# One chunk of h's first products from split parts instead of plain float32

## The edit

The first three chunks of h stay plain, the fourth (chunk 3) is made from split parts; x2's products with chunk 3 stay plain. So ScalarE and VectorE also split chunk 3, ahead of chunk 4. On VectorE the statistics of groups 4 and 5 (`x_halves(4)`, `x_halves(5)`, batch 3), and what follows from them, stand behind later low parts. ScalarE's root of batch 3 moves from behind chunk 6 to behind chunk 7.

```diff
+    PLAIN_H = 3
...
-            nc.scalar.activation(spare[:, 0:1], ln_eps[:], ACT.Sqrt).then_inc(hi_ready, PLAIN)
+            nc.scalar.activation(spare[:, 0:1], ln_eps[:], ACT.Sqrt).then_inc(hi_ready, PLAIN_H)
...
-                if 0 <= g - 2 < PLAIN * PER_CHUNK // TILES:
+                if 0 <= g - 2 < -(-PLAIN_H * PER_CHUNK // TILES):
...
-                         (6, lambda: h_hi_part(3)), (6, lambda: root(3, batch_tiles(3))), (7, lambda: x2_hi_part(4)),
+                         (6, lambda: h_hi_part(3)), (7, lambda: root(3, batch_tiles(3))), (7, lambda: x2_hi_part(4)),
...
-            for c in range(PLAIN, CHUNKS):
-                adj_hi_part(0, c, held=c >= RING + PLAIN)
+            for c in range(PLAIN_H, CHUNKS):
+                adj_hi_part(0, c, held=c >= RING + PLAIN_H)
...
-            work = plan([(4, lambda: x2_lo_part(2)), (4, lambda: h_lo_part(2)),
-                         (4, lambda: x_halves(4)), (4, lambda: x_halves(5)), (5, lambda: x_moments(3)),
-                         (5, lambda: x2_lo_part(3)), (6, lambda: h_lo_part(3)), (6, lambda: x_scale(3)),
-                         (7, lambda: x2_lo_part(4)), (7, lambda: x_halves(6)), (8, lambda: h_lo_part(4)),
-                         (8, lambda: x_halves(7)), (8, lambda: x_moments(4)), (9, lambda: x2_lo_part(5)),
-                         (9, lambda: x_scale(4)), (9, eps_plus_2), (10, lambda: h_lo_part(5)),
-                         (11, lambda: x2_lo_part(6)), (12, lambda: h_lo_part(6)), (13, lambda: x2_lo_part(7)),
-                         (14, lambda: h_lo_part(7)), (14, square_lo_part)])
+            work = plan([(4, lambda: x2_lo_part(2)), (4, lambda: h_lo_part(2)), (5, lambda: x2_lo_part(3)),
+                         (5, lambda: x_halves(4)), (6, lambda: h_lo_part(3)), (6, lambda: x_halves(5)),
+                         (6, lambda: x_moments(3)), (7, lambda: x_scale(3)), (7, lambda: x2_lo_part(4)),
+                         (8, lambda: h_lo_part(4)), (8, lambda: x_halves(6)), (8, lambda: x_halves(7)),
+                         (9, lambda: x2_lo_part(5)), (9, lambda: x_moments(4)), (9, lambda: x_scale(4)),
+                         (9, eps_plus_2), (10, lambda: h_lo_part(5)), (11, lambda: x2_lo_part(6)),
+                         (12, lambda: h_lo_part(6)), (13, lambda: x2_lo_part(7)), (14, lambda: h_lo_part(7)),
+                         (14, square_lo_part)])
...
-            for c in range(PLAIN, CHUNKS):
-                adj_lo_part(0, c, held=c >= RING + PLAIN)
+            for c in range(PLAIN_H, CHUNKS):
+                adj_lo_part(0, c, held=c >= RING + PLAIN_H)
...
-                if c % 2 == 0:
+                if c % 2 == 0 or c == PLAIN_H:
                     pe.wait_ge(h_lo_ready, c // 2 + 1)
...
                 for c in chunks:
-                    plain_h(c)
+                    if c < PLAIN_H:
+                        plain_h(c)
+                    else:
+                        pe.wait_ge(lo_ready, c + 1)
+                        first_block_h(c)
```

More of the change, by code:

```diff
@@ L790, in _ @@
             nc.vector.memset(spare[:, 5:6], 0.0).then_inc(y_ready, 1)
-            nc.vector.memset(spare[:, 6:7], 0.0).then_inc(lo_ready, PLAIN)
+            nc.vector.memset(spare[:, 6:7], 0.0).then_inc(lo_ready, PLAIN_H)
             for parity in range(2):
```

## The computation

```python
h = jnp.maximum(_layernorm(x, axis=-1), 0.0)
# both branches: ax = a @ x ; h = ax + (1.0 + eps[0]) * ax ; three relu layers
x = x + _L0_gnn_ref(h, L0_gnn_x2, adj, adj, ...)
h = jnp.maximum(_layernorm(x, axis=-1), 0.0)
x = x + _L1_gnn_ref(h, adj, W1, W2, b)   # again adj @ (...)
```

## Where the time went without the edit

| what | before |
| --- | --- |
| median of 3 executions | 687.61 us (687.58 to 688.76) |
| profiled execution: its time, its span | 688.0 us, 686.3 us |
| TensorE matmul busy | 681.8 us (99%) |
| VectorE busy | 556.4 us (81%) |
| ScalarE busy | 391.7 us (57%) |
| 6.11 to 19.55 us: TensorE, VectorE, ScalarE busy of 13.44 | 13.44, 11.35, 9.92 us |
| 21.34 to 31.00 us: the same, of 9.66 | 9.66, 9.46, 9.32 us |

### Profiler output for the unedited kernel

One profiled execution on the slowest core, in us unless ns is written; L12 is line 12 of the kernel. 1 busy time (PEld: TensorE's weight loads), 2 busy tenths in 40 slices (PEclk: granted clock), 3 DMA queues, 4 the chain that ended last, 5 costly groups with the idle time before them and its releaser, 6 DMA issues.

```text
span 686.3 us, 10002 instructions
## 1 busy us (share of the span) xinstructions
PE 681.8 (99%) x3102; PEld 563.1 (82%) x3102; DVE 556.4 (81%) x1078; ACT 391.7 (57%) x536; POOL 14.8 (2%) x35
## 2 busy tenths in 40 slices
PE   9999999999999999999999999999999999999998
PEld 5788888888888888888888888888888888888886
DVE  6986679569866976886697679679988999999996
ACT  5887433641653364245427433744887767877774
POOL 0100000000000000000000000000001000000000
DMA  8995543553345245434524543585699999999961
GB/s 332 412 358 175 162 149 119 168 179 114 122 154 182 92 153 159 146 114 161 183 94 151 165 148 115 172 297 174 212 337 399 333 315 313 419 412 414 414 263 31
DMA packets 47546, 151.15 MB, mean 220 GB/s; under 512 B 5104, under 2 KB 9360, under 8 KB 47520
## 3 DMA queue, kind: packets, MB, share of 16 engines
q1 hardware_dynamic: 46144, 146.56, 60.1%
q0 software_dynamic: 1376, 4.29, 1.6%
HBM read 144.54 MB, written 6.29 MB: 220 GB/s over the span
## 4 chain that ended last, share of the span: by engine, by line
PE 99%; POOL 0%; DVE 0%; issue 0%; POOLq 0%
PE bank L959 29%; PE bank L961 29%; PE bank L960 29%; PE bank L1015 2%; PE bank L1054 2%; PE bank L1004 2%; PE bank L1002 2%; PE bank L1001 2%; PE bank L1029 1%; PE bank L1074 1%; PE bank L1022 1%; PE bank L1116 0%; PE bank L1165 0%; PE bank L1158 0%; DVE normed L948 0%; PE bank L1087 0%
## 5 line engine op out<-in xcount | busy, mean ns | idle before, releaser
L660 DVE TENSOR_TENSOR adj_lo<-adj_raw,adj_hi 128x1024 fp32r<-128x1024 f32 x220 | 264.6, 1221 | 41.9 <-ACT adj_hi L432 39.4
L432 ACT ACTIVATE adj_hi<-adj_raw 128x1024 fp32r<-128x1024 f32 x188 | 197.9, 1063 | 155.0 <-PE bank L961 153.3
L959 PE MATMUL bank<-adj_hi,h_hi 128*128 128x512 f32 x504 | 199.5, 396 | 0.0
L961 PE MATMUL bank<-adj_hi,h_lo 128*128 128x512 f32 x504 | 196.6, 390 | 0.0
L960 PE MATMUL bank<-adj_lo,h_hi 128*128 128x512 f32 x504 | 196.5, 390 | 0.0
L961 PEld LDWEIGHTS bank<-adj_hi,h_lo 128*128 128x128 f32 x504 | 94.6, 188 | 19.9
L959 PEld LDWEIGHTS bank<-adj_hi,h_hi 128*128 128x128 f32 x504 | 94.8, 188 | 19.1 <-DVE adj_lo L660 0.3
L960 PEld LDWEIGHTS bank<-adj_lo,h_hi 128*128 128x128 f32 x504 | 94.8, 188 | 18.6
L959 PE MATMUL bank<-adj_hi,x_hi 128*128 128x512 f32 x248 | 97.1, 392 | 0.0
L961 PE MATMUL bank<-adj_hi,x_lo 128*128 128x512 f32 x248 | 96.7, 390 | 0.0
L960 PE MATMUL bank<-adj_lo,x_hi 128*128 128x512 f32 x248 | 96.6, 389 | 0.0
(11 more groups left out here) (116 smaller groups left out, 576.5 us busy)
## 6 DMA issues: line engine op xcount, KB each, us to landing
adj_raw<-adj_t SPq DMA_DIRECT2D x224, 512.0 KB, 4.4
more_raw<-adj_t SPq DMA_DIRECT2D x32, 512.0 KB, 8.7
x_kept<-x_new POOLq DMA_DIRECT2D x8, 256.0 KB, 2.7
node_b_kept<-node_b_new POOLq DMA_DIRECT2D x8, 256.0 KB, 3.0
x<-x_kept SPq DMA_DIRECT2D x8, 256.0 KB, 4.0
node_b<-node_b_kept SPq DMA_DIRECT2D x8, 256.0 KB, 5.1
staged<-x SPq DMA_DIRECT2D x7, 256.0 KB, 9.4
y<-x SPq DMA_DIRECT2D x3, 512.0 KB, 11.1
```

The lines of the kernel that those rows point to most:

```text
L432: nc.scalar.activation(adj_hi[:, c % RING, :], adj_raw[:, c % RAW_RING, :], ACT.Copy).then_inc(hi_ready, 1)
L660: nc.vector.tensor_tensor(adj_lo[:, c % RING, :], adj_raw[:, c % RAW_RING, :] if raw is None else raw, adj_hi[:, c % RING, :].bitcast(F32) ...
L959: nc.tensor.matmul(acc, hi, right_hi, start=start, stop=False)
L961: return nc.tensor.matmul(acc, lo, right_hi, start=False, stop=stop)
```

## A guess before measuring

The prediction took TensorE to set the end where the change acts. Stalls of 2.5 us less a gain of 0.4 us made 2.1 us slower, a forecast of 689.6 us, range 688.0 to 690.4.

## Timing with the edit

About level: a run takes 0.25% more time than it did.

The changed kernel takes 689.86 us (median of 12, 689.64 to 690.09), the kernel before 688.23 us (median of 12, 687.58 to 688.76). The ratio is 1.0025, 95% interval 1.0018 to 1.0033: slower by about 1.6 us. The profiled execution took 689.72 us with a span of 688.1 us, 1.8 us more than the span before.

What follows compares the result with a forecast made beforehand.

Steps and rivals of the forecast that it cites:

- TensorE sets the end: First block: TensorE's records follow one another without an idle bracket, at 2.72 us for a chunk of twelve split matmuls.
- a stall in front of it reaches the end: First block: TensorE has no idle time later to absorb any stall put in front of it.
- stalls of 0.9 us at chunk 9, 1.0 at chunk 10 and some 0.6 after: TensorE waits forecast from walking VectorE's queue with the traced durations, 2.5 us in all.
- a gain of 0.4: TensorE, h with chunk 3: plain matmuls of at most 1.80 us become six split ones of 1.36.
- the delay of the low part of chunk 10: VectorE's queue: the low part of chunk 10 was forecast about 2.4 us later than before.
- the added subtraction: VectorE forming the low part of chunk 3: claimed as 1.15 us of the 2.4 us delay at chunk 10.
- new waits for ScalarE: VectorE's queue: claimed as the rest of the 2.4 us delay, beyond the 1.15 us for subtraction.
- The strongest way to the other side: Waits for ScalarE shorter than walked, slack holds, only the 0.4 us gain left: 687.2 us; chance of faster 0.02.
- slack of 0.9 us: Before the change, the low part of chunk 10 was ready at 36.1, 0.9 us ahead of TensorE's chunk 10 at 36.98.
- The 2.1 us: Whole kernel: forecast net slowdown, stalls of 2.5 us less the gain of 0.4 us.

## Looking back

### Why the prediction was right, and where it was not

The main cause of the measured 1.6 us (688.23 to 689.86) is the moved statistics (the steps by which VectorE prepares the layernorm of x for later groups of h), not the split of chunk 3. With the statistics moved and chunk 3 left plain the kernel took 689.84 us beside 688.14 for the kernel before (ratio 1.0024, interval 1.0014 to 1.0034); with chunk 3 split and the statistics left in place it took 688.44 (1.0007, interval 0.9998 to 1.0016). The two moves cost together: with only batch 3 (groups 4 and 5) late the ratio was 1.0005 (0.9996 to 1.0014), with only batch 4 (groups 6 and 7) late 1.0001 (0.9992 to 1.0010).

How it comes about: the late scale of batch 3 lets ScalarE normalise group 4 late, and VectorE, which works down its queue in order, waits 0.65 us for the rounded h (`h_hi`) of group 4 before it can form the low part (`h_lo`). Before, the statistics of group 6 stood ahead of this point; now they too stand behind it, with those of group 7, the moments and the scale, in front of the low part of chunk 10 of `adj`. That low part starts at 36.91 us instead of 34.87, and TensorE begins the chunk at 38.17 instead of 36.98. The late rounding of chunk 10 on ScalarE then makes group 5 of h late as well, and TensorE's delay grows to 1.74 us at chunk 12 (44.16 instead of 42.42).

The Trainium skill, "PSUM — Partial Sum Buffer", section "Engine vs sequencer instructions", says that the queues of ScalarE, VectorE and GpSimd are strict FIFO. The trace agrees: ScalarE rounded chunk 10 at 35.79 us, right behind a root for groups 6 and 7 for whose input it had stood idle 3.29 us, where before the change the same rounding began at 32.37.

Point by point:

- That TensorE sets the end, and that a stall in front of it reaches the end, was right. The delay of 1.74 us at chunk 12 became a span 1.8 us longer.
- I had stalls of 0.9 us at chunk 9, 1.0 at chunk 10 and some 0.6 after, less a gain of 0.4: a delay against before of 0.5 us at chunk 9, 1.5 at chunk 10 and 2.1 at the end. This was right in place and too large by 0.3 to 0.4 us throughout: the trace shows 0.11 at chunk 9, 1.19 at chunk 10 and 1.74 at chunk 12. The step that was too large is the delay of the low part of chunk 10: I had 2.4 us, the trace shows 2.04.
- That 1.15 us of this delay is the added subtraction and the rest new waits for ScalarE: this step failed. Without the added subtraction the low part of chunk 10 started at 37.10 us, with it at 36.91. VectorE waited 3.9 us for `h_hi` from 15 to 45 us without it and 2.8 us with it, so the subtraction filled waits. It only just fits: with it VectorE shows no wait from 20.49 us to the 0.65 us wait for group 4. ScalarE's added rounding went into a wait in the same way: without it ScalarE stood idle 0.89 us for the transfer of chunk 6, with it not at all. I added the work and the waits as if both were on the path.
- That 0.4 us is won by the split products holds on TensorE: from the start of the last plain group to chunk 5 it took 5.81 us instead of 6.20. But the gain is not in the time. With the move, TensorE only waits longer for the same low part: 689.86 with the split and 689.84 without it. With the split alone, a wait of 0.69 us at chunk 5 takes it, as both statistics stand in front of that low part and chunk 3's subtraction ahead of them. Subtracting it from the stalls did no harm here, because the stalls were reckoned against the earlier TensorE. With the split and the steps of batch 4 put behind chunks 10 and 11, where VectorE is not late, the gain is still there at chunk 10: TensorE began it 0.20 us later than before (37.18), though its first eight records of plain products had taken 0.55 us longer (4.26 instead of 3.71).
- The strongest way to the other side was that the low part of chunk 10 keeps its slack of 0.9 us and only the gain is left, 687.2 us. The slack does hold where the moved steps of batch 4 stand behind chunks 10 and 11: the whole change with only this altered took 688.07 us (ratio 0.9997, interval 0.9988 to 1.0006), without any wait of TensorE for VectorE from 18 to 50 us. A gain of 0.4 us lies inside that interval, but is not shown.

That the total of 689.6 us came so close to 689.86 was in part luck. The 2.1 us, measured as 1.6, were added to 687.61 us, the median of three executions; in the turns with the change the kernel before took 688.23, 0.6 us more, and the two errors nearly cancel. The split of the causes was wrong as well: 1.15 us of the delay had been given to a subtraction that cost nothing.

What stays open: whether the late batch 3 by itself costs some tenths of a microsecond. Its low part of chunk 10 started at 36.18 us and would be ready at 37.4, but in that execution TensorE arrived at 37.69. The times hint at a cost where TensorE comes early: none of its 11 runs was below 688.17 us, while 12 of the 21 runs of the kernel before in the same set were below 688.0. No trace shows it.

### What to carry to other kernels

When steps of an in-order queue are moved, follow the chain between engines (who waits for whose result, and what then stands behind that wait), and do not only add up the work in the queue: new work of 1.2 us cost nothing where it went into a wait, while moving work from ahead of a wait to behind it cost 1.7 us with no work added. Give a step that another engine needs soon its place ahead of those needed two or three chunks later, and count the slack of each of the next consumers, not only the first. A gain on the busiest engine is worth nothing if its next input is not ready earlier too.

### What was not expected

The time that the first plain products took differs from trace to trace: the first eight records of plain products took 3.71 us in the trace of before, 4.13 after, 4.41 with only batch 3 late and 3.60 with batch 3 put back. TensorE was at its full clock in all of these profiles (1.0 granted over the run); why these products differ stays open. After the change the spread of the times is narrower: 689.64 to 690.09 us over 12 runs, 687.58 to 688.76 over 12 before. That the waits of TensorE for VectorE swallow the early differences is one reading; no run isolated it, and it does not cover everything, since the times of the whole change with the steps of batch 4 put behind chunks 10 and 11, whose profile shows no such wait from 18 to 50 us, also lie close together (687.75 to 688.29 over 11 runs).
